# The last sequence's attention output finished in two halves of tokens, with x added by GpSimd and six gate buffers

**Profile.** How to read it: one execution, slowest core, us unless ns; L and a number is a source line. 1 busy time by engine, 2 the same in 40 slices (tenths; PEclk the granted TensorE clock), 3 DMA queues, 4 the chain that set the end, 5 groups by cost and what they waited for, 6 DMA issues and landing times.

```text
span 287.0 us, 12798 instructions
## 1 busy us (share of the span) xinstructions
PE 267.1 (93%) x5196; PEld 203.0 (71%) x5196; DVE 224.5 (78%) x478; ACT 188.2 (66%) x336; POOL 153.0 (53%) x226
## 2 busy tenths in 40 slices
PE   8899999779998999999999999999999999979882
PEld 3546565547675788888888888888888888856551
DVE  3788997799988578596877859686785968687996
ACT  2345357557458778777777878687776876558960
POOL 3173374112737577867676676768677543463000
PEclk9999999999999999999999999999999999999978
DMA  4799762595564542331424533141425613117743
GB/s 133 206 244 205 147 168 85 145 291 170 170 190 113 138 121 77 89 100 50 122 58 118 145 97 89 54 114 53 120 70 112 143 53 89 30 53 192 213 139 111
DMA packets 52122, 35.98 MB, mean 125 GB/s; under 512 B 5240, under 2 KB 48504, under 8 KB 51936
## 3 DMA queue, kind: packets, MB, share of 16 engines
q1 hardware_dynamic: 47832, 28.90, 37.6%
q0 software_dynamic: 2496, 5.12, 7.1%
q10 hardware_dynamic: 1736, 1.15, 1.6%
HBM read 15.28 MB, written 6.75 MB: 77 GB/s over the span
## 4 chain that ended last, share of the span: by engine, by line
PE 73%; DVE 8%; issue 6%; POOL 4%; ACT 3%; DMA 3%; SPq 1%; ACTq 0%; POOLq 0%; DVEq 0%
PE bank L1368 14%; PE bank L1282 13%; PE bank L1376 12%; PE bank L1333 12%; PE bank L1192 4%; PE bank L1290 4%; PE bank L1352 3%; PE bank L1262 2%; DVE row_max L829 2%; PE bank L1360 2%; ACT probs L769 2%; PE bank L1199 1%; PE bank L1185 1%; PE bank L1166 1%; POOL v_diag L547 1%
## 5 line engine op out<-in xcount | busy, mean ns | idle before, releaser
L829 DVE TENSOR_REDUCE row_max<-bank 128x2 f32<-128x512 f32 (+3 forms) x176 | 105.4, 625 | 19.9 <-PE bank L1270 17.3
L769 ACT ACTIVATE probs<-bank 128x512 f32<-128x512 f32 (+1 forms) x176 | 89.3, 559 | 41.4 <-PE bank L1290 41.0
L1282 PE MATMUL bank<-qk_stack 64*64 64x64 bf16 (+3 forms) x1024 | 61.4, 237 | 4.1 <-ACT probs L769 2.4
L1262 PE MATMUL bank<-qk_stack 64*64 64x64 bf16 (+3 forms) x1024 | 61.5, 236 | 1.0 <-DMA qk_stack<-parts 0.7
L561 POOL DMA_INDIRECT expert_rows<-y_slot,token_of x39 | 38.6, 989 | 35.9 <-PE bank L1368 21.5
L539 POOL DMA_INDIRECT xs_slot<-normalised_rows,from_row x39 | 39.7, 1018 | 21.4 <-PE bank L1290 13.9
L1282 PEld LDWEIGHTS bank<-qk_stack 64*64 64x64 bf16 x1024 | 34.6, 108 | 21.5 <-issue 9.0
L746 ACT ACTIVATE w_slots<-w_all 128x1156 f32 x39 | 45.5, 1168 | 2.4 <-issue 1.8
L1333 PE MATMUL bank<-probs,v_diag 128*32 128x64 f32 (+3 forms) x1024 | 45.7, 307 | 1.1 <-issue 1.0
L1368 PE MATMUL bank<-xsT_slot,w_slots 128*128 128x128 f32 x312 | 44.2, 285 | 0.2 <-issue 0.2
L1290 PE MATMUL bank<-cb 64*64 64x128 bf16 (+2 forms) x352 | 43.7, 242 | 0.0
(11 more groups left out here) (131 smaller groups left out, 345.0 us busy)
## 6 DMA issues: line engine op xcount, KB each, us to landing
qk_stack<-parts SPq DMA_DIRECT2D x120, 64.0 KB, 2.7
qk_stack<-parts SPq DMA_DIRECT2D x32, 128.0 KB
w_all<-w_experts SPq DMA_DIRECT2D x16, 256.0 KB, 3.5
x_all<-x SPq DMA_DIRECT2D x7, 512.0 KB, 5.6
normalised_rows<-xn_all SPq DMA_DIRECT2D x4, 512.0 KB, 4.3
xn_all<-expert_rows SPq DMA_DIRECT2D x8, 256.0 KB, 4.6
out<-xn_all SPq DMA_DIRECT2D x7, 256.0 KB, 3.3
xs_slot<-normalised_rows,from_row POOLq DMA_INDIRECT x39, 3.6
```

The lines of the kernel that those rows point to most:

```text
L769: act.activation(probs[:, m % PROBS, 0:w], bank[:, 0:w], ACT.Exp).then_inc(emptied, 1)
L829: dve.tensor_reduce(row_max[b % 2][:, n, pairs[0]:pairs[-1] + 1], bank[:, 0:ln_u * len(pairs)].rearrange("p (c k) -> p c k", k=ln_u), AX.X ...
L1262: pe.matmul(bank[to, c * ln_u:(c + 1) * ln_u], q[rows, p, n * BLK:(n + 1) * BLK], k[rows, p, 0:(n + 1) * BLK], start=(c == 0), stop=False, ...
L1282: pe.matmul(bank[rows, c * ln_u:(c + 1) * ln_u], k[rows, p, kb * BLK:(kb + 1) * BLK], q[rows, p, kb * BLK:], start=(c == 0), stop=False, s ...
```

**Old kernel.**

| what | value |
|---|---|
| median of three runs | 288.09 us (287.35 to 289.64) |
| profiled execution: its own time, its span | 288.79 us, 287.0 us |
| TensorE matmuls busy | 267.1 us (93%) |
| VectorE busy | 224.5 us (78%) |
| ScalarE busy | 188.2 us (66%) |
| GpSimd busy | 153.0 us (53%) |
| chain that ended last | PE 73%, DVE 8%, issue 6%, POOL 4%, ACT 3%, DMA 3% |

**Task.**

```python
xn = layernorm(x)
s = attention(xn)            # softmax(q k / sqrt(8) + bias + mask) @ v, then @ Wp.T
g = silu(experts(xn))        # top-1 of 8: relu(xn @ W1 + b1) @ W2 + b2
out = x + s * g
```

**Patch.** The last sequence's value bursts write the tokens 0 to 127 to `pv_bank` and the tokens 128 to 255 to another bank (a key block that reaches into both halves takes two matmuls in place of one). Causality ends the first half with the second burst, so VectorE turns, divides and turns back that half ahead of the second, and projection, product with the gate, addition of x and store go by half too, in banks of their own. In all chunks but the last half-chunk x is added by GpSimd, in its program's order, after VectorE's product. ScalarE's tanh has six buffers (each half of one of the three expert weight slots) in place of two.

```diff
@@ -140,6 +140,7 @@
 
 CHUNK = 4
 CHUNKS = NT // CHUNK
+GATES = 6
 FIRST_LOAD = TURNS[-1] + 2
 LOAD_AT = {divmod(FIRST_LOAD + c, NG): c for c in range(CHUNKS)}
 GATE_AT = {divmod(FIRST_LOAD + n, NG): c for c, n in enumerate((4, 5, 6, 8, 9, 10, 11, 12))}
@@ -203,6 +204,7 @@
                 if t > 0:
                     vec.append(("y", t - 1))
     act.append(("s", NB - 1))
+    vec += [("values_late",), ("s_late",)]
     return {key: (n % 4, n // 4) for n, key in enumerate(vec)}, {key: (n % 3, n // 3) for n, key in enumerate(act)}
 
 
@@ -331,7 +333,7 @@
         rt = xs_slot[:, :, :, :].rearrange("p r j d -> p (r j d)")[:, 0:3 * NT * E].rearrange("p (c n) -> p c n", c=3)
         y_slot = sb("y_slot", [P, 3, D])
         y_tok = xn_all
-        gate_e = [w_slot[r][:, 0:CHUNK * D].rearrange("p (j d) -> p j d", d=D) for r in range(2)]
+        gate_e = [w_slot[r][:, h * CHUNK * D:(h + 1) * CHUNK * D].rearrange("p (j d) -> p j d", d=D) for r in range(3) for h in range(2)]
 
 
         names = """x_in0 x_in1 x_in2 x_in3 x_in4 dense_in ident_in constants_in masks_in later_in br_in b1_in b1_pad b1_spread nmax_r2 zero_src lora_ps w_eff_done first_layers_in second_layers_in
@@ -342,7 +344,7 @@
             v_done x_again0 x_again1 x_again2 x_again3 pv_ps pv_read rz_done o_norm_done oT_done b1_done b1_cols_done crow_diag_done
             w_done xs_in0 xs_in1 xs_in2 xs_in3 xs_in4 xs_in5 xs_in6 xs_in7 y_out0 y_out1 y_out2
             gathered0 gathered1 gathered2 gathered3 gathered4 gathered5 gathered6 gathered7 tanh_done gate_done gated_done
-            added_vec last_done stored""".split()
+            added last_done stored""".split()
         S = {n: sem(n) for n in names}
         vec_full, vec_empty = ([sem(f"vec_{n}{k}") for k in range(4)] for n in ("full", "empty"))
         act_full, act_empty = ([sem(f"act_{n}{k}") for k in range(3)] for n in ("full", "empty"))
@@ -461,7 +463,7 @@
 
             def store_out(c):
 
-                sp.wait_ge(S["added_vec"], c + 1)
+                sp.wait_ge(S["added"], c + 1)
                 tiles = slice(CHUNK * c, CHUNK * (c + 1))
                 sp.dma_start(out_tiles[:, tiles, :], y_tok[:, tiles, :]).then_inc(S["stored"], 16)
 
@@ -503,11 +505,12 @@
             for c in range(CHUNKS - 1):
                 if c not in STORE_AT.values() or [at for at, n in STORE_AT.items() if n == c][0] >= (NB, 0):
                     store_out(c)
-            sp.wait_ge(S["added_vec"], CHUNKS)
+            sp.wait_ge(S["added"], CHUNKS)
             sp.dma_start(out_tiles[:, NT - 4:NT - 2, :], y_tok[:, NT - 4:NT - 2, :]).then_inc(S["stored"], 16)
-            sp.wait_ge(S["last_done"], 1)
-            sp.dma_start(out_tiles[:, NT - 2:NT, :], y_tok[:, NT - 2:NT, :]).then_inc(S["stored"], 16)
-            sp.wait_ge(S["stored"], (CHUNKS + 1) * 16)
+            for j in range(2):
+                sp.wait_ge(S["last_done"], j + 1)
+                sp.dma_start(out_tiles[:, NT - 2 + j, :], y_tok[:, NT - 2 + j, :]).then_inc(S["stored"], 16)
+            sp.wait_ge(S["stored"], (CHUNKS + 2) * 16)
 
 
         @block.gpsimd
@@ -586,6 +589,12 @@
                 pool.tensor_tensor(nmax_rem2[:, :, :], nmax_rem[:, :, :], nmax[r][:, :, 1, :], ALU.add).then_inc(S["nmax_r2"], 1)
                 pool.wait_ge(S["nmax_r2"], b - 1)
                 pool.tensor_scalar(nmax[r][:, :, 2, :], nmax_rem2[:, :, :], -1.0, None, ALU.mult).then_inc(S["nmax3"], 1)
+
+            def add_x(c, tiles):
+
+                pool.wait_ge(S["gated_done"], c + 1)
+                pool.wait_ge(S[f"x_again{CHUNK * c // X_AGAIN}"], 16)
+                pool.tensor_tensor(y_tok[:, tiles, :], y_tok[:, tiles, :], x_all[:, tiles, :], ALU.add).then_inc(S["added"], 1)
 
             pool.wait_ge(S["nmr_done"], 1)
             normalise(3)
@@ -629,6 +638,10 @@
                         tile_numbers()
                     if i + 1 < NB and g == FILL_V:
                         fill_v(i + 1)
+                    if (i, g) in GATED_AT:
+                        c = GATED_AT[i, g]
+                        add_x(c, slice(CHUNK * c, CHUNK * (c + 1)))
+            add_x(CHUNKS - 1, slice(NT - 4, NT - 2))
 
 
         @block.scalar
@@ -730,8 +743,8 @@
 
                 tiles = slice(CHUNK * c, CHUNK * (c + 1))
                 act.wait_ge(S[f"gathered{c}"], 16)
-                wait(act, "gate_done", c - 1)
-                act.activation(gate_e[c % 2], y_tok[:, tiles, :], ACT.Tanh, scale=0.5).then_inc(S["tanh_done"], 1)
+                wait(act, "gate_done", c + 1 - GATES)
+                act.activation(gate_e[c % GATES], y_tok[:, tiles, :], ACT.Tanh, scale=0.5).then_inc(S["tanh_done"], 1)
 
             def turn_rows(q):
                 bank, emptied = wait_act_full(act, "rows", q)
@@ -1065,19 +1078,13 @@
 
                 tiles = slice(CHUNK * c, CHUNK * (c + 1))
                 dve.wait_ge(S["tanh_done"], c + 1)
-                dve.scalar_tensor_tensor(y_tok[:, tiles, :], gate_e[c % 2], 1.0, y_tok[:, tiles, :], ALU.add, ALU.mult).then_inc(S["gate_done"], 1)
+                dve.scalar_tensor_tensor(y_tok[:, tiles, :], gate_e[c % GATES], 1.0, y_tok[:, tiles, :], ALU.add, ALU.mult).then_inc(S["gate_done"], 1)
 
             def gated(c, tiles):
 
                 wait_act_emptied(dve, "s", (tiles.stop - 1) // 2)
                 dve.wait_ge(S["gate_done"], c + 1)
                 dve.tensor_tensor(y_tok[:, tiles, :], y_tok[:, tiles, :], s_all[:, tiles, :], ALU.mult).then_inc(S["gated_done"], 1)
-
-            def add_x(c, tiles):
-
-                dve.wait_ge(S["gated_done"], c + 1)
-                dve.wait_ge(S[f"x_again{CHUNK * c // X_AGAIN}"], 16)
-                dve.tensor_tensor(y_tok[:, tiles, :], y_tok[:, tiles, :], x_all[:, tiles, :], ALU.add).then_inc(S["added_vec"], 1)
 
             for i in range(NB):
                 for g, units in enumerate(GROUPS):
@@ -1126,20 +1133,36 @@
                     if (i, g) in GATED_AT:
                         c = GATED_AT[i, g]
                         gated(c, slice(CHUNK * c, CHUNK * (c + 1)))
-                        add_x(c, slice(CHUNK * c, CHUNK * (c + 1)))
-            turn_values(NB - 1)
-            invert(NB - 1)
-            divide(NB - 1)
-            turn_back(NB - 1)
+
+            def turn_half(j):
+
+                dve.wait_ge(S["pv_ps"], NB * NPV - 1 + j)
+                if j == 0:
+                    wait_act_full(dve, "s", NB - 2)
+                bank = pv_bank if j == 0 else vec_bank[VEC["values_late",][0]]
+                turned = o_turned[:, 2 * P * j:2 * P * (j + 1)]
+                dve.transpose(turned, bank[:, 0:2 * P]).then_inc(S["pv_read"], 1)
+                dve.wait_ge(S["pv_read"], NB + j)
+                dve.reciprocal(rz[:, H * j:H * (j + 1)], turned.rearrange("p (c k) -> p c k", k=16)[:, :, DH]).then_inc(S["rz_done"], 1)
+                dve.wait_ge(S["rz_done"], NB + j)
+                dve.tensor_tensor(o_norm[:, P * j:P * (j + 1)].rearrange("p (c d) -> p c d", d=DH), turned.rearrange("p (c k) -> p c k", k=16)[:, :, 0:DH],
+                                  rz[:, H * j:H * (j + 1)].unsqueeze(2).to_broadcast([P, H, DH]), ALU.mult).then_inc(S["o_norm_done"], 1)
+                dve.wait_ge(S["o_norm_done"], NB + j)
+                dve.transpose(oT[:, P * j:P * (j + 1)].rearrange("p (k h x) -> p k h x", h=2, x=2 * DH),
+                              o_norm[:, P * j:P * (j + 1)].rearrange("p (h k x) -> p k h x", h=2, x=2 * DH)).then_inc(S["oT_done"], 1)
+
+            def finish_half(j):
+
+                bank, _ = wait_act_full(dve, "s", NB - 1) if j == 0 else wait_vec_full(dve, "s_late")
+                then(dve.scalar_tensor_tensor(y_tok[:, NT - 2 + j, :], bank[:, 0:D], 0.5, y_tok[:, NT - 2 + j, :], ALU.mult, ALU.mult))
+                dve.tensor_tensor(y_tok[:, NT - 2 + j, :], y_tok[:, NT - 2 + j, :], x_all[:, NT - 2 + j, :], ALU.add).then_inc(S["last_done"], 1)
+
+            turn_half(0)
             gated(CHUNKS - 1, slice(NT - 4, NT - 2))
-            add_x(CHUNKS - 1, slice(NT - 4, NT - 2))
-
-
-            tiles = slice(NT - 2, NT)
-            bank, _ = wait_act_full(dve, "s", NB - 1)
-            then(dve.scalar_tensor_tensor(y_tok[:, tiles, :], bank[:, 0:2 * D].rearrange("p (j d) -> p j d", d=D), 0.5,
-                                          y_tok[:, tiles, :], ALU.mult, ALU.mult))
-            dve.tensor_tensor(y_tok[:, tiles, :], y_tok[:, tiles, :], x_all[:, tiles, :], ALU.add).then_inc(S["last_done"], 1)
+            turn_half(1)
+            dve.wait_ge(S[f"x_again{NT // X_AGAIN - 1}"], 16)
+            finish_half(0)
+            finish_half(1)
 
 
         @block.tensor
@@ -1334,6 +1357,34 @@
                                          probs[:, (b * NU + w) % PROBS, c * ln_u:(c + 1) * ln_u], start=(kb == 0 and half == 0), stop=(kb == NBLK - 1),
                                          skip_group_check=True)
                 last.then_inc(S["pv_ps"], 1)
+
+            def last_values(burst):
+
```

(34 more changed lines are left out.)

**After the run.** Run time went up by 1.5%.

The changed kernel takes 293.84 us (median of 10 runs, 292.51 to 295.71) where the kernel before takes 289.79 us (median of 10, 287.35 to 291.69): ratio 1.0148, 95% interval 1.0103 to 1.0194. It is 4.05 us slower. The profiled execution took 294.65 us, its span is 292.8 us. Some executions are slower at a lower granted clock, and all ratios here are of the others, so they can differ a little from the ratio of two medians.

What follows compares the result with a forecast made beforehand. The prediction took VectorE, filled by the gating, to bind in the last two sequences, and VectorE and TensorE in turn after the last burst. Sum: 288.1 - 0.35 - 0.95 - 0.4 = 286.4 us, range 284.9 to 287.9.

Steps and rivals of the forecast that it cites:

- The end of the program: After the last burst VectorE and TensorE work strictly in turn, and two VectorE steps of 0.42 us end the kernel.
- Three adds leave VectorE's queue ahead of the transpose: Ahead of the last sequence's first burst: the transpose starts about 1 us earlier, TensorE's 0.95 us of idleness go.
- GpSimd needs about 1.3 us for an add: GpSimd's adds of x: about 1.3 us each, two ahead of the value matrix's last fill, which has over 2 us to spare.
- The way to slower that the prediction named: Adds slowed to twice that hold the last fill back 2 to 3 us; with half-clock matmuls 289.5 us; slower by over 1%: 0.06.
- The first half is turned while TensorE still finishes the second: In the tail, the first half is turned and divided while TensorE finishes the second: -0.95 us.
- the four steps of turning and dividing: In the tail after the last burst, VectorE's four steps shrink by some 0.55 us.
- The rest: In the tail, half a projection, then two halves of two steps, the first partly behind the matmul: some 0.4 us less.
- Holding the clock at 1.00: After TensorE's shorter wait the granted clock may stay at 1.00, saving another 1 us; chance less than half, counted as -0.4.
- The two bursts with twice the matmuls: The last sequence's first two bursts have twice as many matmuls: 0.4 us more for the first, 0.2 for the second.

**Why the prediction was wrong.**

Forecast were 286.4 us, 1.7 us less than before; the kernel became 4.05 us slower. The main cause is that GpSimd's program now ends late: the execution ended some 6.7 us after its last operation (286.13 us, the span's end at 292.8). So the end came 2.4 to 2.7 us later than the last store alone would have it: 4.65 us lie behind VectorE's last operation, where 1.94 to 2.28 us do when GpSimd ends early. It is shown by the changed kernel with the last three chunks' adds back on VectorE: its ratio to the kernel before is 1.0046 (1.0013 to 1.0080) in place of 1.0148 (1.0103 to 1.0194), and the time behind VectorE's last operation falls to 1.94 us. One wait for VectorE's last product with `s_all` at the end of GpSimd's program in the kernel before, with no work behind it, gave the ratio 1.0104 (1.0021 to 1.0186), that is 4.0 us by the medians, and 3.0 us in the trace from S, the start of the transpose of sequence 13's values (of 0 to 15), to the end.

Step by step:

- **The end of the program.** The prediction let VectorE's last two steps end the kernel, as they did before, where GpSimd was done at 264.83 us and the span ended at 287.0. It had no term for an engine that finishes later than before. This step failed, and it is the largest part of the loss: +2.37 of 3.86 us in the traces, from 2.28 to 4.65 us behind VectorE's last operation.
- **Three adds leave VectorE's queue ahead of the transpose, so 0.95 us of TensorE's idleness go.** This step failed. The transpose of the values of the sequence before the last, which TensorE's first burst for the last sequence waits for, started 11.49 us after S in place of 10.64, and the idleness grew to 1.79 us. The adds left VectorE's queue (four stood ahead of that transpose before, not three), but while GpSimd adds from SBUF, VectorE's products `(tanh + 1) * y` and with `s_all` wait: up to 1.77 us for one of 0.68. Seven adds less saved VectorE 4.8 us, and its longer products took 4.1 us of that back. With eight idle GpSimd adds beside the whole kernel before, VectorE's products lasted 990 and 1078 ns in the mean and the kernel took 10.3 us more; with zero fills of 1.06 us in their places they lasted 684 and 674 ns. So GpSimd's adds, which read SBUF, hinder VectorE's operations with two inputs there, and its fills, which only write it, do not. The Trainium skill, "SBUF — State Buffer", section "Who interferes with whom", says that a VectorE instruction with two SBUF inputs contends with a GpSimd instruction that reads SBUF, not with one that only writes it, and that the order of issue decides which of the two waits. The traces agree: a product that began at 274.12 us during an add ended 0.55 us after it, at 275.87, and the transpose of a PSUM bank took 0.70 us beside a running add (275.80 us in the changed kernel).
- **GpSimd needs about 1.3 us for an add.** A free one did (1.27 us), most took 1.65 to 1.71 us because they waited in turn. The way to slower that the prediction named had adds slowed beside VectorE, but let them hold up the fill of the value matrix; that fill was done at 273.65 us, and TensorE's burst at 276.60 us waited for VectorE's transpose, which ended at 276.50.
- **The first half is turned while TensorE still finishes the second, -0.95 us.** This step failed too. For the four steps of turning and dividing the size was right: those of the second half took 1.41 us where the four whole ones took 2.06, -0.65 for the forecast -0.55. The rest, from there to VectorE's last end, shrank from 1.68 to 1.50 us, by 0.18 where 0.4 was forecast: the last half projection ran at a granted clock of 0.50 and took 0.80 us, more than the whole one before (0.71 us at 1.00). The place was wrong. VectorE had only 0.19 us of idle time ahead of that transpose before, so the first half's steps do not fill a gap, they stand in front of the second's. Eight half steps and two half finishes in place of four and one, and a product and an add that had been hidden behind the projection and now stood between the halves, took VectorE 4.99 us in place of 3.73, +1.26 us, both with all adds on VectorE and with the last three chunks' adds there. In the changed kernel they took 5.58 us, as GpSimd's adds ran beside two of them: one step of the division lasted 0.60 us in place of 0.29, and the product 1.13 us in place of 0.38.
- **The clock and the doubled matmuls.** Holding the clock at 1.00 was given less than half. In the changed kernel TensorE had no matmul from 274.81 to 276.60 us, and the granted clock was 0.50 from 276.60 to 279.0 us. The two bursts with twice the matmuls were forecast to cost 0.4 and 0.2 us more; the first took 1.96 us, against 1.84 before at nearly the same clock (0.50 and 0.54 in the mean), the second 0.91 against 0.86. With all adds on VectorE the clock did hold at 1.00 there, the first burst took 1.12 us, and TensorE's last burst ended 17.3 us after S, 1.2 us earlier than before. That gained nothing: VectorE took up the first half only 18.36 us after S and the second at 20.45, where it had taken up the whole at 18.62 before. Both times TensorE had waited 0.95 us ahead of the burst; why the clock fell in one trace and not in the other stays open.

So from S on the changed kernel is 0.36 us ahead when VectorE begins to turn the last sequence's values; its last steps lose 1.85 us, of which the halves make 1.26 and the waits for GpSimd's adds, less the one add that GpSimd took over there, the other 0.59; and 2.37 us more lie behind VectorE's last operation. The sizes are from single traces. By the timed runs, with all adds on VectorE the kernel had the ratio 1.0041 (0.9998 to 1.0084) to the kernel before, so that the halves lose is not clear of noise there, but a gain of more than 0.1 us is outside the interval.

**What to carry to other kernels.**

When work moves to an engine that used to finish early, ask first when its program will end: late work on GpSimd here cost 2.4 us of the 3.9 us lost in the traces, though its last add ended 2.0 us ahead of VectorE's last operation. Before elementwise work goes from VectorE to GpSimd, look at whether VectorE's operations beside it read two tensors from SBUF; if so, the two engines take turns, and the move gives back most of what it saves (4.1 of 4.8 us here). Splitting a step for overlap needs idle time on the engine that executes the step: the idle time in front of it in the timeline (0.19 us here) says how much there is.

**What the runs showed of the hardware.**

- The span ended 6.65 to 6.73 us after GpSimd's last instruction in four kernels, whether that was an add or a zero fill, and 6.9 us after a mere wait was met. What GpSimd or the closing of the program does in that time isn't visible in the traces and stays open.
- The closing wait that grows (0.2 to between 2.9 and 3.9 us) is booked on TensorE's sequencer by the profile, which infers releasers; the engine that was really late had to be found by moving its end alone.
- VectorE's operations with two SBUF inputs and GpSimd's adds alternate: products of 0.68 us lasted up to 1.77 us, adds of 1.27 us up to 1.79 us. Zero fills on GpSimd left the same products at 0.68 us.
